# The down weight made ternary tile by tile in the feed forward part

### Which function is being tuned?

```python
def bitlinear(x, w, scale):
    w_abs = jnp.abs(w)
    thr = jnp.mean(w_abs) * 0.7
    wq = jnp.sign(w) * (w_abs > thr).astype(w.dtype)
    return jnp.einsum('bsd,od->bso', x, wq * scale)

def ffn(x):
    gate = bitlinear(x, gate_w, gate_scale)   # gate_w, up_w: 2048 x 512
    up = bitlinear(x, up_w, up_scale)
    return bitlinear(silu(gate) * up, down_w, down_scale)   # down_w: 512 x 2048

x = x + layernorm(attn(layernorm(x)))   # x: 2 x 512 x 512, 32 heads of 16
x = x + layernorm(ffn(layernorm(x)))
```

### What does the change do?

The first block no longer makes the down weight ternary; it only sums it and makes its threshold. The 16-bit copy of the ternary down weight, its widening at the start of the third block, and GpSimd's comparison of the last chunk go. The two buffers in the value tile now hold the four down chunks, two after two, and the chunks 2 and 3 of the up weight move into the ordinary buffers. In the third block the down weight is loaded a second time, in 16 tiles of 256 KB through six buffers; GpSimd makes the comparison with the threshold and VectorE the ternary tile, two hidden steps ahead of its use. The loop over the hidden steps is unrolled.

```diff
-            buffer_of = {"q": 0, "k": 1, 0: 2, 1: 3, 2: 4, 3: 5, 4: 0, 5: 1, 6: 6, 7: 7, "v": 2, 8: 3, 9: 4, 10: 5, 11: 0}
+            buffer_of = {"q": 0, "k": 1, 0: 2, 1: 3, 2: 4, 3: 5, 4: 0, 5: 1, 8: 6, 9: 7, 6: 2, 7: 3, 10: 6, 11: 7, "v": 4}
+            sum_order = [0, 1, 2, 3, 4, 5, 8, 9, 6, 7, 10, 11]
...
-            sums_after = {5: 0, 9: 1, 17: 2}
-            act_after = {0: [0], 2: [1, 2], 3: [3], 4: [4], 5: [5], 6: [6], 7: [7], 9: ["v"], 10: [8], 11: [9], 12: [10],
-                         13: [11]}
-            dve_with = {5: [("t", 0), 0], 6: [1], 8: [2], 9: [3], 10: [("t", 1), 4], 11: [5], 12: [6], 14: [7],
-                        17: [("t", 2), 8], 20: [9], 21: [10], 22: [11]}
-            pool_with = {9: ["v"], 17: [11]}
-            loads_after = {1: [6, 7], 5: ["v"], 6: [8], 7: [9], 8: [10], 9: [11]}
+            sums_after = {5: 0, 11: 1, 14: 2}
+            act_after = {0: [0], 2: [1, 2], 3: [3], 4: [4], 5: [5], 6: [8], 7: [9], 8: [6], 9: [7], 10: ["v"], 11: [10],
+                         12: [11]}
+            dve_with = {5: [("t", 0), 0], 6: [1], 8: [2], 9: [3], 11: [("t", 1), 4], 12: [5], 13: [6], 14: [7, ("t", 2)]}
+            pool_with = {10: ["v"]}
+            loads_after = {1: [8, 9], 6: [6], 7: [7], 8: [10, 11, "v"]}
...
                         if n == NQK:
-                            act.wait_ge(s_tern, 8)
+                            act.wait_ge(s_asum, 3 * CH)
...
                 for b in range(B):
-                    step(b, b * HT, 0, 0, 0)
-                    step(b, b * HT + 1, 1, 1, 1)
-                    with eng.Fori(1, HT // 2) as i:
-                        for a in range(2):
-                            step(b, b * HT + 2 * i + a, 2 * i + a, a, None)
+                    for k in range(HT):
+                        step(b, b * HT + k, k, k % 2, k)
                     step(b, (b + 1) * HT, None, 0, HT)
...
-                        pe.wait_ge(c_down, HT // 4)
...
+                    if b == 0 and k != 0:
+                        pe.wait_ge(d_tern, k)
...
-                for h in range(0, HT, 4):
-                    dve.tensor_copy(down_t[:, h:h + 4, :], down_t16[:, h:h + 4, :]).then_inc(c_down, 1)
+                def down_ternary(h):
+
+                    dve.wait_ge(d_gt, h + 1)
+                    dve.scalar_tensor_tensor(out=down_t[:, h, :], in0=d_raw[:, h % RD, :], scalar=nthr[:, 2:3],
+                                             in1=d_above[:, h % RA, :], op0=ALU.is_lt, op1=ALU.subtract).then_inc(d_tern, 1)
+
+                for h in range(AHEAD):
+                    down_ternary(h)
...
+                        if b == 0 and k + AHEAD < HT:
+                            down_ternary(k + AHEAD)
...
+                def above(h):
+
+                    pool.wait_ge(d_load[h % RD], 16 * (h // RD + 1))
+                    wait(pool, d_tern, h - RA + 1)
+                    pool.tensor_scalar(d_above[:, h % RA, :], d_raw[:, h % RD, :], thr[:, 2:3], None, ALU.is_gt).then_inc(d_gt, 1)
...
+                for first, last, ts in ((0, 4, (0, 1, 2, 3)), (4, 6, (4, 5)), (6, HT, (6, 7))):
+                    for h in range(first, last):
+                        above(h)
+                    for t in ts:
+                        x2_low(t)
...
+                for h in range(HT):
+                    wait(sp, d_tern, h - RD + 1)
+                    sp.dma_start(d_raw[:, h % RD, :], downT[:, h, :]).then_inc(d_load[h % RD], 16)
```

More of the change, by code:

```diff
@@ L73, in sandwich_block @@
         up_t = sb("up_t", [P, KT, HID], F16)
-        down_t16 = sb("down_t16", [P, HT, D], BF16)
+        thr = sb("thr", [P, 3], F32)
+        nthr = sb("nthr", [P, 3], F32)
         gs_n = sb("gs_n", [P, HT], F32)
@@ L144, in sandwich_block @@
             tot = sb("tot", [P, 3], F32, ph)
-            thr = sb("thr", [P, 3], F32, ph)
-            nthr = sb("nthr", [P, 3], F32, ph)
             turned = [ps(f"turned{i}", [P, L], F32, ph) for i in range(TB)]
@@ L175, in sandwich_block @@
             s_above = sem("above_ready")
-            s_above_p = sem("above_ready_by_gpsimd")
             s_v = sem("v_bias_added")
@@ L229, in load_raw @@
                             sp.wait_ge(s_wL, "qkv".index(before) + 1)
+                        elif before < 2 * CH:
+                            sp.wait_ge(s_tern, before + 1)
                         else:
-                            sp.wait_ge(s_tern, before + 1)
+                            sp.wait_ge(s_asum, sum_order.index(before) + 1)
                     if buffer_of[item] >= RAW:
@@ L302, in add_bias @@
                     pool.tensor_tensor(v_sb[:, t, :], v_sb[:, t, :], bv_sb[:, :], ALU.add).then_inc(s_v, 1)
[L304 to L308, removed]
                 for n in range(len(units)):
@@ L315, in _ @@
                     for j in pool_with.get(n, []):
[L316 to L319, removed]
+                        w_low(2)
             @block.tensor
@@ L334, in threshold_sum @@
                 def threshold_sum(m):
-                    pe.wait_ge(s_asum, CH * (m + 1))
+                    pe.wait_ge(s_asum, max(sum_order.index(j) for j in range(CH * m, CH * m + CH)) + 1)
                     wait(pe, s_thr, m)
@@ L383, in abs_sum @@
                     wait_raw(act, j)
-                    if j:
-                        act.wait_ge(s_asum, j)
+                    wait(act, s_asum, sum_order.index(j))
                     act.activation(junk[:, :], raw_buffer(j), ACT.Abs, accum_out=asum[:, j:j + 1]).then_inc(s_asum, 1)
@@ L456, in threshold @@
                     dve.wait_ge(s_thr, m + 1)
-                down_v = down_t16[:, :, :].rearrange("p (a h) d -> p a (h d)", a=CH)
-                dests = [gate_t, up_t, down_v]
+                dests = [gate_t, up_t]
                 def ternary(j):
                     m = j // CH
[L464 to L472, removed]
+                    wait(dve, s_tern, j)
+                    dve.tensor_scalar(above[:, :], raw_buffer(j), thr[:, m:m + 1], None, ALU.is_gt).then_inc(s_above, 1)
+                    dve.wait_ge(s_above, j + 1)
                     dve.scalar_tensor_tensor(out=dests[m][:, j % CH, :], in0=raw_buffer(j), scalar=nthr[:, m:m + 1],
-                                             in1=over[:, :], op0=ALU.is_lt, op1=ALU.subtract).then_inc(s_tern, 1)
+                                             in1=above[:, :], op0=ALU.is_lt, op1=ALU.subtract).then_inc(s_tern, 1)
                 def rest_part(n, kind, c):
@@ L823, in sandwich_block @@
             hidL = sb("hidL", [P, 2, L], F32R, ph)
-            c_down = sem("down_widened")
+            RD = 6
+            RA = 4
+            d_raw = sb("d_raw", [P, RD, D], F32, ph)
+            d_above = sb("d_above", [P, RA, D], BF16, ph)
+            AHEAD = 2
+            d_load = [sem(f"down_raw_loaded{i}") for i in range(RD)]
+            d_gt = sem("down_above_ready")
+            d_tern = sem("down_ternary_ready")
             c_ident = sem("ident16_made")
@@ L1168, in _, with x2_low @@
                 pool.tensor_copy(ident16[:, :], identf[:, :]).then_inc(c_ident, 1)
-                for t in range(TT):
+                def above(h):
+                    pool.wait_ge(d_load[h % RD], 16 * (h // RD + 1))
+                    wait(pool, d_tern, h - RA + 1)
+                    pool.tensor_scalar(d_above[:, h % RA, :], d_raw[:, h % RD, :], thr[:, 2:3], None, ALU.is_gt).then_inc(d_gt, 1)
+                def x2_low(t):
                     pool.wait_ge(c_hi, t + 1)
```

### What does the profiler show before the change?

The page is one execution under the profiler, slowest core; times in us unless marked ns, Lnnn a source line. Parts: engine busy times, 40 slices in busy tenths (PEclk is TensorE's granted clock), DMA queues, the critical chain, the costliest instruction groups (busy, mean ns, idle before and its releaser), DMA issues. The chain is left out here.

```text
span 504.3 us, 8255 instructions
## 1 busy us (share of the span) xinstructions
PE 441.6 (88%) x2519; PEld 251.6 (50%) x2534; DVE 317.9 (63%) x573; ACT 233.0 (46%) x394; POOL 139.4 (28%) x181
## 2 busy tenths in 40 slices
PE   1889858849999999999987997999999999999980
PEld 1677646633454454454433443545555645555550
DVE  5856998999877877787724498642222375222236
ACT  2578656300766766766674246522222524222222
POOL 0813785879333333432432012100000100000000
PEclk9899979885999999999999997999999999999996
DMA  8966784453635435336035000000000002000002
GB/s 294 414 219 251 240 300 152 111 93 60 123 66 103 87 65 113 76 66 119 5 101 193 1 1 0 1 0 0 0 0 0 1 0 85 0 0 0 0 0 84
DMA packets 28054, 43.16 MB, mean 86 GB/s; under 512 B 4096, under 2 KB 22528, under 8 KB 25984
## 3 DMA queue, kind: packets, MB, share of 16 engines
q1 hardware_dynamic: 28032, 42.89, 29.5%
HBM read 34.36 MB, written 8.39 MB: 85 GB/s over the span
## 5 line engine op out<-in xcount | busy, mean ns | idle before, releaser
L773 DVE TENSOR_REDUCE mx<-s 128x1 f32<-128x512 f32 (+3 forms) x176 | 105.8, 636 | 22.9 <-PE s L668 22.4
L742 ACT ACTIVATE probs<-s 128x512 f32<-128x512 f32 (+1 forms) x176 | 93.4, 553 | 48.6 <-PE s L685 46.3
L1149 DVE SCALAR_TENSOR_TENSOR hid<-up_ps,us_n,silu 128x512 f32<-128x512 f32 x32 | 24.0, 751 | 82.9 <-PE up_ps L952 82.3
L665 PE MATMUL s<-w_sb 96*128 96x512 bf16 (+3 forms) x256 | 68.0, 321 | 7.5 <-PEq L122 6.4
L685 PE MATMUL s<-w_sb 98*128 98x512 bf16 (+3 forms) x256 | 62.9, 300 | 4.4 <-ACT probs L742 1.9
L952 PE MATMUL gate_ps<-x2T,gate_t 128*128 128x512 f16 x256 | 62.5, 388 | 1.9 <-ACT x2T L983 1.9
L952 PE MATMUL up_ps<-x2T,up_t 128*128 128x512 f16 x256 | 60.5, 379 | 0.0
L934 PE MATMUL down_ps<-w_sb,hidH 128*128 (+1 forms) x128 | 56.2, 439 | 2.4 <-DVE hidL L1152 2.4
L360 PE MATMUL proj<-xT,w_sb 128*128 128x512 f32 x192 | 48.3, 413 | 7.7 <-DVE rest L482 5.5
L934 PE MATMUL down_ps<-w_sb,hidL 128*128 (+1 forms) x128 | 50.6, 396 | 0.0
L1034 ACT ACTIVATE hidH<-hid 128x512 fp32r<-128x512 f32 x32 | 20.2, 632 | 63.0 <-DVE hid L1149 63.0
(11 more groups left out here) (105 smaller groups left out, 584.1 us busy)
## 6 DMA issues: line engine op xcount, KB each, us to landing
raw<-in_gateT SPq DMA_DIRECT2D x4, 1024.0 KB, 12.6
raw<-in_downT SPq DMA_DIRECT2D x4, 1024.0 KB, 10.8
q_parts<-parts SPq DMA_DIRECT2D x24, 128.0 KB
k_parts<-parts SPq DMA_DIRECT2D x24, 128.0 KB
w_sb<-q_parts SPq DMA_DIRECT2D x16, 192.0 KB, 3.2
w_sb<-k_parts SPq DMA_DIRECT2D x16, 192.0 KB, 3.8
v_sb<-in_x SPq DMA_DIRECT2D x8, 256.0 KB, 6.2
raw<-in_upT SPq DMA_DIRECT2D x2, 1024.0 KB, 10.6
```

Of the source, the lines that this page charges most:

```text
L665: pe.matmul(bank[:, h, :], qs(s)[0:ROWS, h0 + h, (r - 1) * P:r * P], ks(s)[0:ROWS, h0 + h, 0:r * P], start=True, stop=False, skip_group_ch ...
L742: act.activation(probs[k][:, h0:h0 + heads, :], s2[u % BANKS][:, 0:heads * r * P].rearrange("p (h t) -> p h t", h=heads), ACT.Exp, scale=f ...
L773: dve.tensor_reduce(maxima[:, h0:h0 + heads, r - 1], s1[u % BANKS][:, 0:heads * r * P].rearrange("p (h t) -> p h t", h=heads), AX.X, ALU.m ...
L1149: dve.scalar_tensor_tensor(out=hid[:, a, :], in0=u_ps[a][:, :], scalar=us_n[:, bass.ds(ht, 1)], in1=silu[:, a, :], op0=ALU.mult, op1=ALU.m ...
```

### How long did it take before?

| What | Value |
|---|---|
| time of three runs, median (lowest to highest) | 511.9 (509.91 to 512.73) |
| span of the profiled execution | 504.3 |
| busy PE / DVE / ACT / POOL in the span | 441.6 / 317.9 / 233.0 / 139.4 |
| busy PE / DVE / ACT / POOL from 80 to 100 us | 16.09 / 18.05 / 7.81 / 13.65 |
| busy PE / DVE / ACT / POOL from 100 to 120 us | 13.07 / 18.60 / 1.80 / 17.27 |
| granted TensorE clock, 80 to 100, 100 to 120, 340 to 420 us | 0.91, 0.76, 1.00 |
| one pass over a hidden tile on VectorE (L1149), mean | 0.751 |
| gate, up and down matmuls of one feed forward step | 1.74, 1.73, 1.86 |
| load of a 1 MB chunk of the down weight, median from issue to landing | 10.8 |

### Did it help?

The edit cost 3.0% of the run time.

The changed kernel takes 525.93 us in the median of four runs (525.47 to 526.4) against 512.11 us for the kernel before (509.91 to 512.73). The ratio is 1.030, with a 95% interval of 1.0255 to 1.0344: it is slower by about 13.8 us. Ratios are taken over undisturbed executions alone, so they can differ a little from the ratio of the medians.

A forecast was written before the change was run, and what follows sets the result against it. The prediction took the first stage's in-order engines, held by late loads, as the bound: the stage ends about 10 us later, near 122, plus 1 us in the feed forward part; it predicted 521 us, range 510 to 525.

The forecast's parts named there:

- the late up chunk: First stage: up chunk 2, loadable only after unit 6, lands at 61 to 65 us.
- the late low part of unit 8: First stage, GpSimd: the low part of unit 8 comes at about 67 us.
- three loads behind it with the value weight last: First stage: behind unit 8's low part SyncE issues three loads of 1 MB, the value weight last.
- the threshold of the up weight: First stage, VectorE: stands behind ScalarE's copy of unit 11, so it comes at about 82 us instead of 64.
- the five value units: End of first stage, TensorE: start only after the rest of unit 15 and take 15.5 us; stage ends near 122.
- the landing of the value weight: First stage: the value weight lands at 77 to 80 us, against 59.8 before.
- the four up chunks: First stage, VectorE: take 22 to 25 us and now end near 105 us.
- The saved tail: End of first stage: without VectorE's last down weight pass, attention alone would start at about 106.5, some 5.4 us earlier.
- one pass ahead of the statistics: Feed forward part, VectorE: one pass of about 0.75 us falls ahead of the statistics, adding 1 us.

### Why was the prediction wrong, and where it was right?

**The main cause.** The first stage became longer by 14.6 us, against the trace of the kernel before that is like the changed kernel's, because the change put its loads and sums into another order, not because work was moved. In this stage each engine works through a fixed list, so a load that is late also holds what stands behind it. Chunk 2 of the up weight gave its early place to a chunk of the down weight and was loaded only behind unit 6 (a unit is one projection of 12 matmuls, with the work of the other engines on its result); it held ScalarE for 10.13 us. The load of the value weight stood behind unit 8, which ScalarE then delivered late, as the last of three loads, and held ScalarE for another 11.71 us. VectorE, which sets the pace of the stage, waited 21.4 us for ScalarE in these two places; saving the tail of the down weight at the end gave 7.0 us back (0.94 us ahead of the first score matmul instead of 7.97). With the whole stage put back into the old order and the down weight still made ternary in the feed forward part, the kernel took 503.1 us, a ratio of 0.9886 to before (0.9805 to 0.9967). With only the value weight and two down chunks issued one unit earlier, it took 511.1 us, a ratio of 1.0001 (0.995 to 1.0051); in its trace 3.4 us of the gain are there ahead of the loads that were moved, from a collision of VectorE and GpSimd that the last section describes. With the whole change the ratio is 1.030 (1.0255 to 1.0344).

**The direction and the chain were right.** The prediction, 521 us with a range of 510 to 525, saw the late up chunk, the late low part of unit 8 (GpSimd's last piece of a unit, behind which SyncE stores it and issues the next loads), three loads behind it with the value weight last, the threshold of the up weight behind that, and the five value units last of all. Each link is in the trace in this order.

**The term that was mis-sized: the landing of the value weight.** It was put at 77 to 80 us and came at 87.67. Two parts add up. First, up chunk 2 was put at 61 to 65 us and came at 68.4, and so the low part of unit 8 ended at 72.7 and not at about 67. The load issued at that place had landed at 65.7 in the trace that the estimate started from, so 61 to 65 was early from the start; and that trace was a short one: in a second trace of the kernel before, with the collision, the stage ended 3.4 us later. The changed kernel's trace is of this long kind, and it shows the same 3.4 us: in a trace of the short kind, taken with only later loads moved, unit 6 was done at 54.5 and up chunk 2 there at 64.86, against 57.9 and 68.4. Second, the value weight, last of three loads of 1 MB, landed 15.0 us behind the low part of unit 8 and not 10 to 13: it was issued 2.9 us behind it and took 12.0 us more. As the first of the three it landed after 9.2 us. So the threshold of the up weight came at 91 us instead of 82, and the stage ended at 129.9 us instead of 122. The rest of the chain held: the four up chunks took 22.3 us (22 to 25 were forecast), and the last value units 13.9 us (15.5 were forecast from a trace in which their granted clock was 0.89; here it was 1.00). The sum was also small by its own terms: 10 us in the first stage and 1 us in the feed forward part on top of 511.9 are about 523 us, not 521. With 525.9 us the time lies 0.9 us above the range.

**The saved tail.** The prediction gave it 5.4 us, nearly all of the 6.4 us between the last value projection and the first score matmul, in which TensorE waited for VectorE's last pass over the down weight. With the first stage back in its old order and the move kept, the attention started 7.7 us earlier than in the short trace of before, the one that is like it. Of these, 5.5 us are the gap between the last value projection and the first score matmul (0.94 us instead of 6.41), and 2.2 us a value phase that ended earlier (103.33 instead of 105.53); the prediction had only the first part.

**The third block.** One microsecond was forecast, for one pass ahead of the statistics; it measured 2.7 in the changed kernel. Of this 1.7 us are the first eight projection matmuls at a lower granted clock (5.40 against 3.70 us), which the forecast did not hold; 0.6 us are a longer wait of TensorE behind the first statistics (1.39 against 0.77), where 1 was forecast. The loss of clock does not belong to the move in every execution: with the old order in the first stage the same matmuls took 3.70 us, and the block 231.9 us against 231.4 and 231.6 in the two traces of before. Why the granted clock was lower there (0.88 against 1.00) in three of the four traces with the new third block stays open.

**What else stays open.** With the value weight and two down chunks issued one unit earlier, the attention still started 11.0 us later than with the whole stage in the old order. VectorE's waits for the late up chunks account for 10.0 us of this, but no run moved these chunks alone. The same run was 4 us faster than was expected of it; its trace is of the short kind and that of the changed kernel of the long one, which is worth 3.4 us, but how often each kind falls among the timed runs was not counted.

### What carries over to other kernels?

Work that is taken off an engine is worth only what its stage ends earlier; where the move needs new buffers, look at which loads have to wait for them, and price every engine that runs its list in order up to the load at its head. Issue the load that the next phase starts with ahead of loads that nobody waits for, and as early as its buffer is free: here one line of the issue table was worth 2 to 3% of the time (ratio to before 1.0001 instead of 1.030, of which up to 3.4 us may come from the collision described below). And take a second trace of the kernel before, where a wait in it may fall one way or the other.

### What did the runs show of the hardware?

When GpSimd began a subtraction with two SBUF inputs before VectorE had begun the last of four normalising passes of 128x512, that pass stood still until the subtraction was done: it took 4.73 us instead of 0.54, the four together 6.11 us instead of 1.91, and it ended 0.3 us behind GpSimd's 4.5 to 4.8 us. When the last pass had begun first, it was not held. Which case an execution falls into hangs on half a microsecond. In the six traces here ScalarE began its copy of the query weight, which the subtraction waits for, at 9.04, 9.05 and 9.27 us in the three long cases, and at 9.59, 9.59 and 10.63 us in the three short ones; of the two traces of the kernel before, the one in which this load landed earlier had the longer first stage, by 3.4 us. The same subtraction on the value weight, from 60.48 to 65.13 us with the first stage in its old order, fell on a VectorE pass over a gate chunk that began at 60.70 and took 6.58 us instead of 2.35 to 3.14. The Trainium skill, "SBUF — State Buffer", section "SBUF: two separate sides", calls the port pair that VectorE and GpSimd share an exclusive lock: of a GpSimd instruction and a VectorE instruction that uses the pair (in a 2-port mode, or with two SBUF inputs), whichever starts first has it for the whole instruction. The passes of 4.73 and 6.58 us agree with that.
